# Attention gates of an audio tower layer: running products in place of logarithms, and half 0's routing moved

## The chip, the cores and the metric

One core of a Trainium2 chip runs the whole program once. The metric is the device time of one execution in microseconds (us). Profiles give the span from the first to the last instruction of one execution, and that execution's own device time beside it. Engine names: PE is TensorE, DVE VectorE, ACT ScalarE, POOL GpSimd, SP SyncE (which issues most transfers).

## The reference

The input x is 64 x 5000. One layer does three things:

```
h = einsum('bg,egp->bep', x, weight * mask) + tok_bias     # 64 x 16 x 128, G = 5000
h = h + attn(layernorm(h))
h = h + ffn(layernorm(h))

attn(y):  x = rms_norm(y) * gamma
          q, k, v = split(x @ w_qkv + b_qkv)               # 8 heads of 64
          a = sigmoid(x @ w_a + b_a)
          a_cum = exp(cumsum(log(clip(a, 1e-10, 1))))       # over the 16 tokens of a sample
          q = q * 64**-0.5 * a_cum
          k = k * (1 / max(a_cum, 1e-8))
          out = where(causal, q @ k.T, 0) @ v               # no softmax
          return out @ w_out + b_out
ffn(y):   each token goes to the one expert of 8 with the largest softmax(y @ Ws + bs):
          (gelu(y @ W1[e] + b1[e]) @ W2[e] + b2[e]) * its probability
```

The weight tensor of the first product is 16 x 5000 x 128 in float32, 41 MB.

## The kernel before, in words

**Halves.** The 16 tokens of each sample are cut into half 0 (tokens 0 to 7) and half 1 (tokens 8 to 15); each half has 512 (sample, token) pairs, held as 4 tiles of 128. For each half the weights stream in 20 chunks (`NCH`) of 1 MB through a ring of five slots. DVE multiplies a chunk by the mask in place (`mask_chunk`, L684, or L677 for the first chunk of a half, which holds the last full row tile and the 8 left-over rows), PE multiplies it with x into one PSUM bank (`multiply_chunk`, L1013), and the semaphore `used` gives the slot back to SP for the next chunk. Chunks 0 to 19 are half 0's, 20 to 39 half 1's.

**Attention of half 0 runs between half 1's chunks.** Where a chunk stands between attention steps is written out by hand: `after(stage)` on PE and on DVE takes as many chunks as `PE_AHEAD[stage]` and `DVE_AHEAD[stage]` say, in half 0 only. What is left comes at the end of half 0's pass ("route"). Half 1's attention then runs without a stream.

**One half's pass.** DVE adds the token bias to the sums (`hraw`, L782), takes mean and variance (`moments`, bn_stats L688 and bn_aggr L695), POOL takes the power -0.5 (`scale`, L499), DVE normalises (`xn`, L791), PE transposes (L1065), ACT copies with gamma and a permutation of columns into `xnT` (L549). Then:
- gates: PE multiplies with `wa_sb` (L1074), ACT takes exp(-z) (`gate_sum`, L598), DVE adds 1 and clips (`clip`, L804): this is 1/a. ACT takes its logarithm (`gate_log`, L564), DVE sums it along the tokens with a scan over two head pairs at a time, 1024 columns (`scan`, L818), caps it at 40 (`ginv`, L825), ACT takes exp(-sum) and exp(sum) (L556, L559). In half 1 the last column of half 0's sums is added to the first gate (L816).
- per head pair `hp` of 4: PE makes keys and queries (L1112, L1118), ACT adds their biases (L584, L589), DVE scales them (`scaled_key_query`: `ks` L831, `qs` L836). PE multiplies them (`scores`, L1137), DVE applies the causal mask (`mask_scores`, L858 in half 0: four pieces of 64 x 256 a head pair; L850 in half 1: two of 128 x 512), PE multiplies with the values (`mix`, L1158), ACT copies to `aoT` (L629), PE projects (`project`, L1172).
- values: PE makes them (L1084, L1091), ACT copies them (half 1: two of the eight copies on DVE, `even_values` L865). Half 0's values are also rearranged into `vv_both` for half 1 by two transfers that POOL issues (L513).
- DVE adds the residual (`h1`, L896), PE transposes it, ACT copies, PE makes router logits (L1207); DVE takes moments, POOL the power -0.5 again (L518), DVE finds the expert (L914 to L922), the probability and each token's slot; POOL scatters rows to HBM (`spread_half`, L493).

`keep_clock(n)` runs n matmuls whose result is not used (L1021). After both halves, 15 tiles of sorted rows go through the experts' two products; ACT runs the gelu.

The wait on the queues is by semaphores, so the order on each engine is that of the program text.

Of the kernel before, what the change touches and what calls it, by code (L numbers as in the profile page):

```python
# [37 lines left out]
INV_FLOOR = 1e-8  # L38

EH = E // 2  # L40
GT = G // P
GREM = G - GT * P
TC = 2
# [17 lines left out]
V_DVE = 2  # L61
NCONST = 16
# [9 lines left out]
WARM_NORM = 18  # L72
# [9 lines left out]
def build(nc, x_t, w_main, w_rest, tok_bias, m_main, m_rest, gamma, w_qkv, bq, bk, b_v, w_a, ba, w_out, b_out,  # L82
          w_s, b_s, w1b1, w2, b2, out):
    ctx = ExitStack()
    with ctx:
# [24 lines left out]
        tokb_bc = sb("tokb_bc", [P, 2, NU * D])  # L110
# [8 lines left out]
        keep = sb("keep", [P, P])  # L119
        keep_both = sb("keep_both", [P, 2, GQ])  # L120
        restart = sb("restart", [P, 2 * HTOK], BF16)
        pow_half = sb("pow_half", [P, 4])
# [26 lines left out]
        scale = sb("scale", [P, NU])  # L149
        xnT = sb("xnT", [P, HTOK])  # L150
        gl = sb("gl", [P, HP, HTOK])
        cum = sb("cum", [P, HP, HTOK])
        ginv = sb("ginv", [P, HP, HTOK])
        kraw = sb("kraw", [P, 2, HTOK])
        qraw = sb("qraw", [P, 2, HTOK])
# [4 lines left out]
        vv = sb("vv", [P, NU, INNER])  # L160
# [29 lines left out]
        bias_p = [b[0:3 * NX, 0:2, :].rearrange("p a b -> p (a b)").bitcast(BF16)[:, 0:NBIAS] for b in (gl, cum, ginv)]  # L190
# [10 lines left out]
        fin = ginv[:, 0, :].rearrange("p (a b) -> p a b", a=4)  # L201
        fin0 = ginv[:, 1, :].rearrange("p (a b) -> p a b", a=4)
        dest = sb("dest", [P, TILES], I32)

        bank = [ctx.enter_context(nc.psum_tensor(f"bank{i}", [P, 512], F32)) for i in range(8)]
# [7 lines left out]
        tokb_in = [sem("tokb_in0"), sem("tokb_in1")]  # L213
# [18 lines left out]
        dve_step = sem("dve_step")  # L232
        const_dve = sem("const_dve")
# [3 lines left out]

        raw_done = sem("raw_done")
# [8 lines left out]
        gate_ln = sem("gate_ln")  # L247
        gate_cum = sem("gate_cum")
        gate_cap = sem("gate_cap")
        gate_a = sem("gate_a")  # L250
        gate_inv = sem("gate_inv")
        v_ps = sem("v_ps")
        v_done = sem("v_done")
        v_even_done = sem("v_even_done")
        vv_moved = sem("vv_moved")
        k_ps = sem("k_ps")
        k_raw = sem("k_raw")
        q_raw = sem("q_raw")
# [4 lines left out]
        att_zeroed = sem("att_zeroed")  # L263
# [36 lines left out]
        def rows_of(c):  # L300

            ts = (GT - 1, GT) if c == 0 else range(TC * (c - 1), TC * c)
            return [(t, P if t < GT else GREM) for t in ts]
# [39 lines left out]
        def att_count(i):  # L343

            return 4 * min(i, HP) + 2 * max(i - HP, 0)

        def value_bank(half, u):

            return bank[(2, 3, 1, 0)[u]] if half else bank[2 + u % 2]

        def load_token_bias(engine, half):
            for s in range(2):
                e0 = half * EH + s * NU
                src = tok_bias[e0:e0 + NU, :].rearrange("(a e) d -> a (e d)", a=1)
                engine.dma_start(tokb_bc[s * B:(s + 1) * B, half, :], src.broadcast_to([B, NU * D]))\
                    .then_inc(tokb_in[half], 16)
# [3 lines left out]
        def _(sp):  # L360
            def load_chunk(n):
# [5 lines left out]
                if c == 0:  # L367
                    sp.dma_start(v[:, 0, :, :], w_main[half, :, GT - 1, :, :]).then_inc(s, 16)
                    sp.dma_start(v[0:GREM, 1, :, :], w_rest[half]).then_inc(s, 16)
                else:  # L370
                    t0 = TC * (c - 1)
                    sp.dma_start(v, w_main[half, :, t0:t0 + TC, :, :]).then_inc(s, 16)

            def load_mask(g):
                t0, t1 = MASK_GROUPS[g]
                if g == 0:
                    sp.dma_start(maskt[:, GT - 1, :], m_main[:, GT - 1, :]).then_inc(mask_in[0], 16)
                    sp.dma_start(maskt[0:GREM, GT, :], m_rest).then_inc(mask_in[0], 16)
                sp.dma_start(maskt[:, t0:t1, :], m_main[:, t0:t1, :]).then_inc(mask_in[g], 16)

            for n in range(2 * NCH):
# [12 lines left out]
                if n == NCH + 6:  # L394
                    load_token_bias(sp, 1)
# [27 lines left out]
        def _(pool):  # L423
            count = [0]

            def link(ins):
# [10 lines left out]
            nc.gpsimd.memset(pow_half[:], -0.5).then_inc(const_pool, 1)  # L437
# [4 lines left out]
            link(nc.gpsimd.memset(keep[:], SCALE))  # L442
            v = keep[:].rearrange("p (b e) -> p b e", e=EH)
            link(nc.gpsimd.affine_select(out=v, in_=v, compare_op=ALU.is_ge, fill=0.0, base=0,
                                         pattern=[[-EH, UB], [0, EH]], channel_multiplier=1))
            link(nc.gpsimd.affine_select(out=v, in_=v, compare_op=ALU.is_ge, fill=0.0, base=EH - 1,
                                         pattern=[[EH, UB], [0, EH]], channel_multiplier=-1))
            nc.gpsimd.affine_select(out=keep[:], in_=keep[:], compare_op=ALU.is_ge, fill=0.0, base=0,
                                    pattern=[[1, P]], channel_multiplier=-1).then_inc(const_pool, 1)

# [13 lines left out]
            link(nc.gpsimd.memset(restart[:], 1.0))  # L464
            nc.gpsimd.memset(restart[:].rearrange("p (b e) -> p b e", e=EH)[:, :, 0:1], 0.0).then_inc(const_pool, 1)
# [20 lines left out]
            pool.wait_ge(bias_done, 1)  # L486
            nc.gpsimd.memset(att[:, 0:2, :, :].rearrange("p a b c -> p (a b c)"), 0.0).then_inc(att_zeroed, 1)
# [817 lines left out]
```

## Time and profile before

| | |
|---|---|
| median of 3 runs | 250.9 us (246.63 to 251.55) |
| profiled execution, device time | 250.61 us |
| its span | 248.9 us |
| PE busy | 195.3 us (78%), 1426 matmuls |
| DVE busy | 181.0 us (73%), 301 instructions |
| ACT busy | 65.5 us (26%) |
| POOL busy | 44.1 us (18%) |
| mean granted TensorE clock | 0.957 of full speed |
| moved from HBM | 52.47 MB read, 5.02 MB written |

The stages, by the time line: half 0's stream to 73 us, attention of half 0 between half 1's chunks to 151 us, half 1's normalisation and attention to 191 us, router and scatter to 207 us, experts to 241 us, then the last stores. Busy shares are means over these stages, so the time line is read stage by stage. A row of instructions gives their start, how long the group took, the engine, the line, and in brackets how long the engine had been idle before it and on whom it waited.

### The profile page before, as it was taken

Reading aid. Unit: us, or ns where it says so; the run is one execution under the profiler, and the core shown is the slowest. Engines: PE = TensorE matmul, PEld = TensorE weight load, DVE = VectorE, ACT = ScalarE, POOL = GpSimd, SP = SyncE. Lnnn points to the kernel's source line nnn. Section 1 sums busy time; section 2 is a strip of 40 time slices with the busy share of each in tenths; the row PEclk is TensorE's granted clock in tenths of the full one; section 3 lists DMA queues with packets and bytes.
Section 4 is the critical chain, followed back from the end, with each engine's and each line's share of the span. In section 5 each row is a group of like instructions: output and inputs, shape, how many; then the busy total and the mean of one; then the engine's idle time right before and its main releaser. Section 6 shows DMA issues by size and latency. Waiting matters only on the chain.

```text
span 248.9 us, 3871 instructions
## 1 busy us (share of the span) xinstructions
PE 195.3 (78%) x1426; PEld 97.7 (39%) x1428; DVE 181.0 (73%) x301; ACT 65.5 (26%) x137; POOL 44.1 (18%) x72
## 2 busy tenths in 40 slices
PE   0383953788765999989499989898797596999990
PEld 0010210222212432334346433433486345999980
DVE  0359699999888699995999966568862776666630
ACT  0200000000001573422100000497731304666640
POOL 7600000200003100200000012134000340355442
PEclk9999799999997799999799999999999899999996
DMA  7999999999999629999759899991000013320000
GB/s 182 397 368 415 424 421 420 342 363 388 409 392 423 252 55 374 347 251 396 309 180 354 284 271 216 371 402 57 0 5 0 3 43 68 80 59 12 16 25 0
DMA packets 18587, 58.34 MB, mean 234 GB/s; under 512 B 2710, under 2 KB 11088, under 8 KB 13320
## 3 DMA queue, kind: packets, MB, share of 16 engines
q1 hardware_dynamic: 16048, 54.58, 61.0%
q0 software_dynamic: 1376, 3.17, 4.4%
q10 hardware_dynamic: 1144, 0.35, 0.7%
q8 instruction: 11, 0.18, 0.3%
q14 instruction: 8, 0.07, 0.1%
HBM read 52.47 MB, written 5.02 MB: 231 GB/s over the span
## 4 chain that ended last, share of the span: by engine, by line
PE 33%; DMA 20%; issue 19%; DVE 18%; POOL 5%; SPq 1%; ACT 1%; DVEq 1%; POOLq 0%; ACTq 0%
DMA ring<-in_w_main 14%; PE bank L1013 10%; DVE ring L684 8%; PE bank L1243 6%; PE bank L1230 6%; DMA ring<-in_w_rest 3%; DMA xT<-in_x_t 3%; PE bank L1074 2%; POOL sorted_rows L493 2%; PE bank L1084 2%; PE bank L1158 2%; PE bank L1172 1%; DVE stats L688 1%; PE bank L1112 1%; PE bank L1241 1%
## 5 line engine op out<-in xcount | busy, mean ns | idle before, releaser
L1013 PE MATMUL bank<-ring,xT 128*64 128x512 f32 (+1 forms) x320 | 81.4, 640 | 29.0 <-DVE ring L684 17.4
L684 DVE TENSOR_TENSOR ring<-ring,maskt 128x2048 f32<-128x2048 f32 x38 | 85.9, 2286 | 13.5 <-DMA ring<-in_w_main 13.2
L1013 PEld LDWEIGHTS bank<-ring,xT 128*64 128x64 f32 (+1 forms) x320 | 21.9, 144 | 80.5 <-DVE ring L684 35.7
L549 ACT ACTIVATE xnT<-bank,gamma_sb 128x512 f32<-128x512 f32 x2 | 2.4, 1184 | 75.5 <-PE bank L1065 75.5
L524 POOL DMA_INDIRECT out_tower<-ginv,dest x15 | 16.0, 1068 | 25.5 <-DVE dest L983 13.9
L650 ACT ACTIVATE cum<-bank,att 128x128 f32<-128x128 f32 x60 | 17.1, 369 | 8.4 <-PE bank L1230 8.4
L1230 PE MATMUL bank<-gl,att 128*128 128x128 f32 x120 | 16.1, 277 | 0.6 <-ACT gl L640 0.6
L1230 PEld LDWEIGHTS bank<-gl,att 128*128 128x128 f32 x120 | 14.6, 192 | 1.1 <-ACT gl L640 1.1
L518 POOL TENSOR_TENSOR scale<-tiny,pow_half 128x4 f32<-128x4 f32 x2 | 2.1, 1035 | 67.3 <-DVE tiny L901 67.3
L1021 PE MATMUL bank<-restart,ones_bf 128*128 128x512 bf16 x52 | 13.3, 416 | 0.2
L981 DVE SCALAR_TENSOR_TENSOR ginv<-bank,ks 128x128 f32<-128x128 f32 x15 | 5.3, 351 | 9.4 <-PE bank L1243 9.3
L629 ACT ACTIVATE aoT<-bank 128x512 f32<-128x512 f32 x8 | 4.8, 598 | 26.7 <-PE bank L1158 26.6
L1243 PE MATMUL bank<-cum 128*128 128x128 f32 x80 | 11.6, 288 | 0.0
L1074 PE MATMUL bank<-xnT,wa_sb 128*128 128x512 f32 x16 | 9.5, 726 | 1.8 <-ACT xnT L549 1.8
L677 DVE TENSOR_TENSOR ring<-ring,maskt 128x1024 f32<-128x1024 f32 (+1 forms) x4 | 4.7, 1228 | 8.3 <-DMA maskt<-in_m_main 7.4
L973 DVE COPY att<-ring 128x516 f32 x15 | 6.4, 429 | 5.9 <-issue 5.7
L1243 PEld LDWEIGHTS bank<-cum 128*128 128x128 f32 x80 | 9.7, 191 | 0.7
L1112 PE MATMUL bank<-xnT,wqkv_sb 128*128 128x512 f32 x16 | 9.2, 659 | 0.6 <-ACT vv_both L574 0.6
L818 DVE TENSOR_TENSOR_SCAN cum<-restart,gl 128x1024 f32<-128x1024 bf16 x4 | 9.2, 2289 | 0.3 <-ACT gl L564 0.3
L493 POOL DMA_INDIRECT sorted_rows<-rows,slot_i x8 | 8.4, 1049 | 5.6 <-DVE slot_i L768 3.5
L1172 PE MATMUL bank<-wout_sb,aoT 128*128 128x128 f32 x64 | 8.2, 281 | 0.7 <-ACT aoT L629 0.7
L1158 PE MATMUL bank<-att,vv 128*64 128x128 f32 x64 | 5.1, 310 | 4.5 <-DVE att L858 4.5
(167 smaller groups left out, 246.5 us busy)
## 6 DMA issues: line engine op xcount, KB each, us to landing
ring<-in_w_main SPq DMA_DIRECT2D x38, 1024.0 KB, 8.9
sorted_rows<-zero_row SPq DMA_DIRECT2D x1, 2904.0 KB, 19.0
ring<-in_w1b SPq DMA_DIRECT2D x1, 2064.0 KB, 13.3
ring<-in_w SPq DMA_DIRECT2D x1, 2048.0 KB, 17.8
maskt<-in_m_main SPq DMA_DIRECT2D x3, 512.0 KB, 13.9
xT<-in_x_t SPq DMA_DIRECT2D x1, 1248.0 KB
ring<-in_w_main SPq DMA_DIRECT2D x2, 512.0 KB
vv_both<-vv POOLq DMA_DIRECT2D x2, 512.0 KB, 8.0
```

What stands on the lines that cost most here:

```text
L493: pool.indirect_dma_start(out=sorted_rows, out_offset=bass.IndirectOffsetOnAxis(ap=slot_i[:, t:t + 1], axis=0), in_=rows[:, t, :], in_offs ...
L524: pool.indirect_dma_start(out=out_rows, out_offset=bass.IndirectOffsetOnAxis(ap=dest[:, j:j + 1], axis=0), in_=fin[:, j % 4, :], in_offset ...
L650: nc.scalar.activation(hid[:, j % 2, o], bank[2 + j % 2][:, o], ACT.Gelu, bias=w1_now[:, j % 3, F + c:F + c + 1]).then_inc(hid_done, 1)
L684: nc.vector.tensor_tensor(v, v, m, ALU.mult).then_inc(masked, 1)
L1013: mm = nc.tensor.matmul(sums(half)[s * B:(s + 1) * B, :], xT[0:k, t, :], v[0:k, i, s * NU:(s + 1) * NU, :], start=(t == GT - 1), stop=(t = ...
L1021: nc.tensor.matmul(bank[7][:], ones_bf[:], restart[:, 0:HTOK], start=True, stop=True)
L1074: nc.tensor.matmul(bank[4 + hp][:], wa_sb[:, hp * P:(hp + 1) * P], xnT[:], start=True, stop=True)\
L1112: nc.tensor.matmul(bank[2][:], wqkv_sb[:, INNER + hp * P:INNER + (hp + 1) * P], xnT[:], start=True, stop=True).then_inc(k_ps, 1)
L1158: mm = nc.tensor.matmul(bank[1][odd * DH:(odd + 1) * DH, t], v, att[:, att_slot(i), odd, t], start=True, stop=True, tile_position=(0, odd ...
L1172: mm = nc.tensor.matmul(bank[2][:, u * P:(u + 1) * P], aoT[:, hp, u * P:(u + 1) * P], wout_sb[:, hp, :], start=False, stop=(u == NU - 1 an ...
L1230: mm = nc.tensor.matmul(bank[2 + j % 2][:, c * P:(c + 1) * P], w1v[:, c, :], sxT[:, j % 4, :], start=True, stop=True)
L1243: mm = nc.tensor.matmul(o, hid[:, j % 2, c * P:(c + 1) * P], w2_now[j % 3][:, c * D:(c + 1) * D], start=False, stop=(c == FC - 1))
```

## The change

- Gates: the scan multiplies in place of adding. `clip` still gives 1/a; the scan computes state = min(restart, state) * (1/a), where `restart` is 2^93, and 1 at the first token of a sample. Its result is 1/a_cum. `gate_log`, the cap at 40 and both exponentials over 1024 columns go. DVE takes the reciprocal of the scan's result over 1024 columns (`invert`), twice a half.
- Keys are scaled by the scan's result. Queries are no longer copied by ACT: DVE reads them from PSUM, adds the bias and multiplies with the reciprocal in one instruction (`scaled_query`). PE's query of a pair waits for `q_done` of the pair before it.
- Token bias: a ninth row of the left-over weight rows (`KREM` = 9), with 1 in mask and x. The bias transfers and the DVE addition go; moments are read from PSUM; ACT copies the sums to `hraw`.
- The power -0.5 is taken on ACT as exp(-0.5 * ln), not on POOL, after either norm.
- PE's transposes write permuted columns, ACT's copy to `xnT` reads and writes contiguously.
- Half 0's scores are written packed, 64 x 64 blocks side by side, so that one instruction masks a head pair in either half (128 x 512 in half 0, 128 x 1024 in half 1). `mix` uses 64-column pieces in both halves, with values in `vv_both`, zeroed once. The rearranging transfers go. All value copies are on ACT.
- Half 0's choice of expert, row parts, probability and slots run on DVE behind half 1's `xn`; PE's `ranks(0)` follows half 1's transposes.
- Order and tables: gates 0 and 1 come first on PE, `key` and `query` are separate, `PE_AHEAD` and `DVE_AHEAD` have new numbers, `WARM_NORM` goes from 18 to 12.

```diff
-PE_AHEAD = {"start": 1, "norm": 0, "gates": 4, "values": 2, "first": 1, "pair0": 2, "pair1": 1, "pair2": 3,
-            "pair3": 2, "project": 2}
-DVE_AHEAD = {"start": 1, "norm": 2, "clip0": 1, "scan0": 1, "clip1": 1, "scan1": 2, "first": 2, "pair0": 2,
-             "pair1": 0, "pair2": 3, "pair3": 4, "project": 6}
+PE_AHEAD = {"start": 1, "norm": 0, "gates": 1, "keys": 0, "values": 0, "first": 3, "pair0": 2, "pair1": 1, "pair2": 3,
+            "pair3": 3, "project": 4, "h1T": 2}
+DVE_AHEAD = {"start": 1, "norm": 3, "clip0": 0, "scan0": 0, "clip1": 0, "scan1": 2, "first": 0, "pair0": 2,
+             "pair1": 0, "pair2": 3, "pair3": 6, "project": 3}
...
             for half in range(2):
+                act.wait_ge(stats_done, half + 1)
...
+                nc.scalar.activation(hraw[:].rearrange("p u d -> p (u d)"), sums(half), ACT.Copy).then_inc(raw_done, 1)
+                act.wait_ge(var_done, half + 1)
+                link(nc.scalar.activation(ln_var[:], tiny[:, :, 1], ACT.Ln))
+                nc.scalar.activation(scale[:], ln_var[:], ACT.Exp, scale=-0.5).then_inc(scale_done, 1)
...
-                nc.vector.tensor_tensor(hraw[:].rearrange("p u d -> p (u d)"), sums(half)[:], tokb_bc[:, half, :],
-                                        ALU.add).then_inc(raw_done, 1)
-                dve.wait_ge(raw_done, half + 1)
-                moments(lambda u: hraw[:, u, :], stats)
+                moments(lambda u: sums(half)[:, u * D:(u + 1) * D], stats, mv, half + 1)
...
                 if half:
 
+                    choose(0)
+                    row_parts(0)
                     dve.wait_ge(cnt_ps, 1)
                     tiles_before(region)
                     link(nc.vector.tensor_tensor(region[:], region[:], room[:], ALU.add))
+                    probability(0)
                     slots(0)
...
                     nc.vector.tensor_tensor_scan(cs.rearrange("p c t -> p (c t)"), restart[:],
-                                                 gs.rearrange("p c t -> p (c t)"), 0.0, ALU.mult, ALU.add)\
+                                                 gs.rearrange("p c t -> p (c t)"), 1.0, ALU.min, ALU.mult)\
                         .then_inc(gate_cum, 1)
+
+                def invert(g):
+
                     dve.wait_ge(gate_cum, 2 * half + g + 1)
...
+                    nc.vector.reciprocal(gl[:, 2 * g:2 * g + 2, :], cum[:, 2 * g:2 * g + 2, :]).then_inc(gate_a, 1)
...
+                def scaled_query(hp):
+                    i = half * HP + hp
+                    dve.wait_ge(q_ps, i + 1)
+                    dve.wait_ge(gate_a, 2 * half + hp // 2 + 1)
                     if i >= 2:
                         dve.wait_ge(sim_ps, i - 1)
-                    nc.vector.tensor_tensor(qs[:, i % 2, :], qraw[:, i % 2, :], gl[:, hp, :], ALU.mult).then_inc(q_done, 1)
+                    nc.vector.scalar_tensor_tensor(qs[:, i % 2, :], bank[3], bq_sb[:, hp:hp + 1], gl[:, hp, :],
+                                                   ALU.add, ALU.mult).then_inc(q_done, 1)
...
                 clip(0)
                 after("clip0")
                 scan(0)
                 after("scan0")
+                scaled_key(0)
+                invert(0)
+                scaled_query(0)
                 clip(1)
                 after("clip1")
...
+                scaled_key(1)
                 scan(1)
+                scaled_query(1)
                 after("scan1")
+                invert(1)
                 after("first")
                 for hp in range(HP):
                     mask_scores(hp)
                     if hp + 2 < HP:
-                        scaled_key_query(hp + 2)
+                        scaled_key(hp + 2)
+                        scaled_query(hp + 2)
                     after(f"pair{hp}")
...
                 gates(0)
+                gates(1)
                 pe.wait_ge(wqk_in, 16)
-                keys_queries(0)
-                gates(1)
-                keys_queries(1)
+                key(0)
+                query(0)
                 after("gates")
                 pe.wait_ge(wv_in, 16)
-                for u in range(NU):
-                    values(u)
+                values(0)
+                key(1)
+                values(1)
+                after("keys")
+                values(2)
+                values(3)
                 after("values")
+                query(1)
                 scores(0)
                 after("first")
```

## Rows read from the trace of the kernel before

**Rows 1.** The page's 40 equal slices, 6.2 us each: busy tenths of two engines.
```profile
PE   0383953788765999989499989898797596999990
DVE  0359699999888699995999966568862776666630
```
**Rows 2.** Stretches: us; busy PE, PEld, DVE, ACT, POOL; granted clock; DMA share; GB/s.
```profile
73.00:88.20 15.20, 12.04 (x27) 4.93 (x28) 11.52 (x20) 5.86 (x8) 3.16 (x4) 0.78 0.79 321
88.20:105.00 16.80, 16.80 (x62) 4.81 (x60) 16.73 (x14) 8.68 (x12) 1.26 (x2) 1.00 0.80 280
105.00:120.00 15.00, 12.18 (x146) 5.65 (x144) 12.16 (x12) 3.35 (x5) 0.00 (x0) 1.00 0.98 328
120.00:138.00 18.00, 16.33 (x143) 9.78 (x145) 17.42 (x20) 1.79 (x3) 0.00 (x0) 0.91 0.74 273
138.00:151.20 13.20, 12.51 (x66) 5.06 (x62) 9.99 (x20) 0.83 (x2) 1.03 (x1) 1.00 1.04 267
158.40:191.30 32.90, 29.76 (x465) 17.73 (x465) 19.87 (x28) 19.33 (x28) 5.23 (x5) 1.00 0.32 130
```
**Rows 3.** Groups by line and shape (count, busy us, mean ns, idle before): DVE, what one column costs.
```profile
L677 DVE TENSOR_TENSOR ring<-ring,maskt 128x1024 f32<-128x1024 f32 x2 | 2.5, 1226 | 8.3 <-DMA maskt<-in_m_main 7.4 <-DMA ring<-in_w_rest 0.9
...
L927 DVE RECIPROCAL rows<-esum 128x4 f32<-128x4 f32 x2 | 0.4, 180 | 0.1
...
L935 DVE TENSOR_TENSOR owner_c<-tile_no,last 128x120 f32<-128x120 f32 x1 | 0.3, 282 | 0.0
```
**Rows 4.** The same view, the shortest DVE row.
```profile
L983 DVE TENSOR_SCALAR dest<-ks 128x1 int32<-128x1 f32 x15 | 2.2, 144 | 0.0
```
**Rows 5.** Transfers: out<-in, queue, count, KB each, median us to landing.
```profile
tokb_bc<-in_tok_bias ACTq DMA_DIRECT2D x2, 128.0 KB, 4.9
```
**Rows 6.** Timeline (start, took, engine) from the stream's end to half 1's gates.
```profile
147.55 3.65 PE L1013 MATMUL bank<-ring,xT 128*64 128x512 f32 x16
...
151.79 3.83 PE L1021 MATMUL bank<-restart,ones_bf 128*128 128x512 bf16 x17
...
152.06 0.69 DVE L782 TENSOR_TENSOR hraw<-bank,tokb_bc 128x512 f32<-128x512 f32 x1
...
154.56 1.00 POOL L499 TENSOR_TENSOR scale<-tiny,pow_half 128x4 f32<-128x4 f32 x1 [4.83 <-DVE tiny L788]
...
157.13 1.18 ACT L549 ACTIVATE xnT<-bank,gamma_sb 128x512 f32<-128x512 f32 x1 [6.24 <-PE bank L1065]
...
158.36 1.98 PE L1074 MATMUL bank<-xnT,wa_sb 128*128 128x512 f32 x4 [0.41 <-ACT xnT L549]
```
**Rows 7.** Timeline of half 0's first gates.
```profile
79.48 3.78 PE L1074 MATMUL bank<-xnT,wa_sb 128*128 128x512 f32 x4 [1.37 <-ACT xnT L549]
```
**Rows 8.** Groups by line and shape: steps that the change removes or repeats.
```profile
L858 DVE TENSOR_TENSOR att<-bank,keep 64x256 f32<-64x256 f32 x16 | 6.8, 422 | 0.5
...
L1158 PE MATMUL bank<-att,vv_both 128*64 128x64 f32 x128 | 4.6, 225 | 1.7 <-DVE att L850 1.7
L1084 PE MATMUL bank<-wqkv_sb,xnT 128*128 128x512 f32 x8 | 4.5, 644 | 0.0
...
L825 DVE TENSOR_SCALAR ginv<-cum 128x1024 f32<-128x1024 f32 x4 | 2.8, 694 | 0.1
```
**Rows 9.** Timeline of half 0, the second mix.
```profile
121.67 1.86 PE L1158 MATMUL bank<-att,vv 128*64 128x128 f32 x16 [3.34 <-DVE att L858]
```
**Rows 10.** Timeline of half 1: second scan, last query, residual, second power.
```profile
173.16 2.29 DVE L818 TENSOR_TENSOR_SCAN cum<-restart,gl 128x1024 f32<-128x1024 bf16 x1
...
181.47 0.69 DVE L836 TENSOR_TENSOR qs<-qraw,gl 128x512 f32<-128x512 f32 x1
...
191.40 0.69 DVE L896 TENSOR_TENSOR rows<-rows,bank 128x512 f32<-128x512 f32 x1 [5.98 <-PE bank L1172]
...
193.49 1.06 PE L1207 MATMUL bank<-wc_sb,xnT 128*128 128x8 f32 x8 [0.69 <-ACT xnT L631]
...
194.77 0.19 DVE L914 TENSOR_TENSOR lg<-bank,scale 128x32 f32<-128x32 f32 x1 [1.16 <-POOL scale L518]
```

More of the change, by code:

```diff
@@ L38 @@
 INV_FLOOR = 1e-8
+CUM_CAP = 2.0 ** 93
 EH = E // 2
@@ L42 @@
 GREM = G - GT * P
+KREM = GREM + 1
 TC = 2
@@ L341, in att_slot, with logit_bank, norm_bank @@
             return i % 2 if i < HP else i % 3
-        def att_count(i):
-            return 4 * min(i, HP) + 2 * max(i - HP, 0)
         def value_bank(half, u):
[L349 to L356, printed above, removed]
+            return bank[(0, 1, 6, 7)[u] if half else (1, 6, 7, 1)[u]]
+        def logit_bank(half):
+            return bank[3]
+        def norm_bank(half):
+            return bank[1 if half else 2]
         @block.sync
@@ L507, in _ @@
                                h_rows[half].rearrange("(u c) (e d) -> (c e) u d", c=UB, e=EH)).then_inc(res_in, 16)
-                if half == 0:
-                    pool.wait_ge(v_done, NU)
-                    for s in range(2):
-                        pr = slice(s * GQ, (s + 1) * GQ)
-                        pool.dma_start(vv_both[pr, :, :].rearrange("p (u s) c -> p u s c", s=2)[:, :, s, :], vv[pr, :, :])\
-                            .then_inc(vv_moved, 16)
-                if half:
-                    spread_half(0)
-                pool.wait_ge(var2_done, half + 1)
-                nc.gpsimd.tensor_tensor(scale[:], tiny[:, :, 1], pow_half[:], ALU.pow).then_inc(scale2_done, 1)
             spread_half(1)
@@ L1146, in mix @@
                         all_values_done()
-                        if half:
-                            pe.wait_ge(vv_moved, 32)
                     else:
                         pe.wait_ge(ao_done, i)
-                    pe.wait_ge(att_done, att_count(i + 1))
-                    w = GQ if half else P
-                    for g in range(HTOK // w):
-                        t = slice(g * w, (g + 1) * w)
+                    pe.wait_ge(att_done, i + 1)
+                    for g in range(NT):
+                        t = slice(g * GQ, (g + 1) * GQ)
+                        ta = t if half else slice(g // 2 * GQ, (g // 2 + 1) * GQ)
                         for odd in range(2):
                             h = 2 * hp + odd
-                            v = (vv_both if half else vv)[:, g, h * DH:(h + 1) * DH]
-                            mm = nc.tensor.matmul(bank[1][odd * DH:(odd + 1) * DH, t], v, att[:, att_slot(i), odd, t],
-                                                  start=True, stop=True, tile_position=(0, odd * DH))
+                            mm = nc.tensor.matmul(bank[1][odd * DH:(odd + 1) * DH, t], vv_both[:, g, h * DH:(h + 1) * DH],
+                                                  att[:, att_slot(i), odd, ta], start=True, stop=True,
+                                                  tile_position=(0, odd * DH))
                     mm.then_inc(ao_ps, 1)
@@ L1176, in _ @@
                 gates(0)
+                gates(1)
                 pe.wait_ge(wqk_in, 16)
-                keys_queries(0)
-                gates(1)
-                keys_queries(1)
+                key(0)
+                query(0)
                 after("gates")
                 pe.wait_ge(wv_in, 16)
-                for u in range(NU):
-                    values(u)
+                values(0)
+                key(1)
+                values(1)
+                after("keys")
+                values(2)
+                values(3)
                 after("values")
+                query(1)
                 scores(0)
@@ L1189, in _ @@
                     if hp + 2 < HP:
-                        keys_queries(hp + 2)
+                        key(hp + 2)
+                        query(hp + 2)
                     if hp + 1 < HP:
@@ L1203, in _ @@
                 mm.then_inc(h1T_ps, 1)
+                after("h1T")
                 pe.wait_ge(h1T_done, half + 1)
-                pe.wait_ge(q_raw, HP * (half + 1))
+                pe.wait_ge(q_done, HP * (half + 1))
                 for u in range(NU):
-                    mm = nc.tensor.matmul(bank[3][:, u * NX:(u + 1) * NX], h1T[:, u * P:(u + 1) * P], wc_sb[:],
+                    mm = nc.tensor.matmul(logit_bank(half)[:, u * NX:(u + 1) * NX], h1T[:, u * P:(u + 1) * P], wc_sb[:],
                                           start=True, stop=True)
```

332 lines of the change are left out of this document (147 added, 185 removed).

## The prediction

> **What bounds the kernel now.** I read the page's slices first. In [rows 1] PE and DVE both stand at 8 or 9 tenths from slice 11 to slice 24, where half 0's attention lies between half 1's chunks, so neither has much room there; PE stays high and DVE falls to 5 to 8 tenths afterwards. Then the stretches. From 73 to 151.2 us [rows 2], first five rows PE is busy 12.04 + 16.80 + 12.18 + 16.33 + 12.51 = 69.9 of 78.2 us and DVE 11.52 + 16.73 + 12.16 + 17.42 + 9.99 = 67.8. The transfers move 267 to 328 GB/s, so this stage is bound by the two engines handing work to each other, PE a little ahead. Half 1's attention, 158.4 to 191.3, has DVE busy 19.9 and ACT 19.3 of 32.9 us [rows 2], last row: no engine is full, it is a chain, and whatever is put on it counts whole. So there are three places: the stream with half 0's attention, the turn to half 1, and half 1's chain.
>
> **The one unknown: a reciprocal over 1024 columns (R).** The trace has none of that width. It has one of 4 columns, 180 ns. An ordinary two-input DVE row costs (1226 - 282) / (1024 - 120) = 1.04 ns a column over a fixed 282 - 125 = 157 ns [rows 3]. So four columns of reciprocal cost 180 - 157 = 23 ns, 5.7 ns each, against 4 ns for an ordinary instruction: R = 157 + 1024 x 5.7 = 6.0 us. Below, if the excess is paid once and not per column, R is the 1.23 us of the ordinary 1024-column row. Above, if the fixed part is only the 144 ns of the shortest row [rows 4], it is 36/4 = 9 ns a column, R = 9.4 us. I take 6.0, because the fixed part of 157 is what two rows of other widths give.
>
> The Trainium skill, page "VectorE: DVE Perf Modes", section "First, the fixed hardware budget", says that the reciprocal runs through divide steps with a repeat count of 8. Read as eight cycles a column at the page's 0.96 GHz this would be an estimate of 8.5 us and a little over, and the sum below would end some 8 us later than mine; read as eight stages passed once it would be near the lower bound. The 180 ns row lies between the two, no run here yet shows which.
>
> **Half 0, up to its xnT.** The bias rows save two transfers of 128 KB on ACT's queue [rows 5] in a stretch that is bound by transfers; 0.26 MB at [rows 2]'s best 328 GB/s is at most 0.8 us, I take 0.6. hraw (0.7 us, [rows 6]) leaves the path; its successor on ACT runs beside bn_aggr. POOL's power took 1.00 us [rows 6] and two hand-overs of about 0.1, two small ACT instructions about 0.5. ACT's copy of 1.18 us [rows 6] wrote scattered columns; a contiguous one like the other PSUM copies should take 0.6 to 0.7. PE's scattered PSUM write takes that over: I cost it at nothing, and bound it by the same 0.5 us in each half. Together 0.7 + 0.7 + 0.5 = 1.9 us. So the gates of half 0, at 79.48 before [rows 7], start at 77.0.
>
> **Half 0's attention.** PE's work hardly changes: a mix of 32 pieces of 64 columns costs 4.6 / 4 = 1.15 us [rows 8], and the 16 of 128 that it replaces stream the same columns. DVE loses the caps (2 x 0.69), 4.0 us of masks (16 x 0.42 = 6.8 [rows 8], against four 512-column instructions of 0.69), and hraw: 6.1 us. It gets 2R = 12 more. Net 6 us more on an engine that had 10.4 idle. Where it bites is read off the order. From T = xnT copied, DVE: three chunks (2048 columns, 2.3 us each by the column price) until T+5.7, clip and scan to T+8.7, key 0 to 9.3, reciprocal to 15.3, query 0 to 15.9, clip, key, scan to 19.4, query 1 20.0, two chunks 24.6, second reciprocal 30.6, first mask 31.3. PE meanwhile: gates, key, query, one chunk, four values (4.5 / 4 us each [rows 8] and their bias rows, 1.4) and key 1, some of it at the lower clock (the granted clock was 0.78 in 73 to 88.2, [rows 2]), until T+15.9; query 1, scores 0, three chunks and pair 2's key and query until about T+25.9. Then mix 0 waits for DVE's mask to T+31.3: a stall of 5 us (R - 1), and PE's remaining 39.3 us of work (15 chunks of 3.65 / 2 = 1.83 [rows 6] are 27.5; a key and query 1.7, two scores 1.4, three mixes 3.5, projection and transposes 5.2) with about 1 us of lower clock after the stall ends the stream at T+71.7. Before, it was 151.2 - 79.4 = 71.8; that contained its own stall of 3.34 us [rows 9] and DVE waits on ACT. So the removed waits pay for the reciprocals there and nothing more; the stream ends 2.5 us earlier, all of it from the start. The queues moved past: SP waits for two small DVE memsets before the mask's left-over rows, while DVE has nothing to do before 7 us; POOL loses the two rearranging transfers, and its vv_both memset falls in its idle first part. Query hp on PE now waits on DVE, which holds nothing that another engine is short of.
>
> **The turn to half 1.** Before: stream end 151.2, hraw 152.06, gates 158.36 [rows 6], 7.2 us. After: statistics at once (DVE no longer has the logits chain before them), 1.8 us to the variance, 0.5 on ACT, xn and transposes 1.5, but PE has logits (1.06) and 12 warm matmuls first and holds the transposes to about 3.7 + 0.75, copy 0.7: 5.2. Then `ranks(0)` waits for the expert choice, seven DVE instructions of 0.22 behind xn, and costs 0.5, and four warm matmuls (17 took 3.83 [rows 6]) another 1.0: gates at 6.6 us. The moved routing (twenty instructions of 0.22, 4.4 us on DVE) is hidden only in part; gain 0.6 us. PE's gates stand behind `ranks(0)`, and through them everything.
>
> **Half 1's chain.** From the gates' start: two gates 1.98 [rows 6] and an exponential of 0.7 behind them 2.7, clip 3.4, first gate's product 3.9, scan (2.29, [rows 10]) 6.2, key 0 6.8, R, then query 0.6, clip 0.6, key 0.6, product 0.4, scan 2.3, query 0.65 = 12.0 + R; second R; mask 0 1.2; key and query 1.25; mask 1 1.2; key and query 1.25 = 16.9 + 2R. Before, last query to residual was 191.40 - 181.47 [rows 10] less its own 0.69, 9.1 us, the scores, mixes and projection; masks in between are the same work in one piece. So it ends at 25.8 + 2R against 32.9, that is 2R - 7.1, +4.9 us at 6.0. What it loses is ACT's logarithm and two exponentials a pair of pairs, and `even_values`. Here nothing hides a reciprocal. After it POOL's power goes for ACT's, but the logits' matmuls (193.49 + 1.06) end just before L914 started at 194.77 [rows 10]: 0.2 us gained.
>
> **Sum** against the profiled execution's 250.61 (span 248.9 and 1.7 around it; 0.3 below the median of 250.9): -2.5 - 0.6 + 4.9 - 0.2 = +1.6, **252.2 us**. In general about 3R - 16.4: no change at R = 5.5, 2% slower (+5.0) from 7.1, 2% faster below 3.8. About 2% is what a measurement of this kernel can tell from no change.
>
> **Rivals.**
> - *The reciprocal runs at a column a cycle* (1.23 us). For it: one instruction of 4 columns is thin evidence, and 23 ns may be a start-up. Against: the fixed 157 ns fits every other width. Then mix 0 doesn't stall, PE goes through its work in 67.8 us, -6.4; turn -0.6; chain 2 x 1.23 - 7.1 = -4.6; -0.2: -11.8, 238.8 us. Chance 0.22.
> - *Nine nanoseconds a column* (R = 9.4), slower than before: DVE holds mix 0 for 8 us in half 0 and stands twice in half 1's chain. 3 x 9.4 - 16.4 = +11.8, 262.4 us; it decides from R = 7.1. For it: 144 ns as a fixed part is a measured row [rows 4]. Against: that row writes a single integer column. Chance 0.13. The Trainium skill's count of eight ("VectorE: DVE Perf Modes", "First, the fixed hardware budget") would by my estimate from that page give about 260.
> - *The ring runs dry.* PE takes two chunks between T and T+17, and nine of the 20 masks stand behind pair 3. With five slots 13 chunks have to land in the last 50 us; at 328 GB/s (3.2 us a chunk) they fit, at 273 (3.8 us) the stream ends 2 to 4 us later. 255 to 256 us. Chance 0.07.
> - *Stall absorbed*: DVE's two chunks in front of the second reciprocal overlap PE's three better than my list, so that the stream ends 3 to 5 us earlier: about 248. Chance 0.10.
>
> **How the numbers follow.** Forecast (R 5 to 7) 0.48, its own range 248 to 257. Faster by over 2% (below 245.9): 0.22 and some of the absorbed and central cases, 0.28. Slower (above 255.9): 0.13, half of the dry ring and the upper end of the forecast, 0.25. Within 2%: 0.47. The range for 8 in 10, with half of the fast case and the 9.4 us case outside: 240 to 258.
>
> **What would show it.** RECIPROCAL rows of 128x1024, four of them: near 6.0 us; under 2 or over 7.5 the rivals. Half 0's gates near 77.0. A wait of PE for DVE's first mask of about 5 us in half 0. The stream's last matmul near 148.7. The four matmuls of half 1's gates 6.6 us behind it, with `ranks(0)` waited for. Half 1's residual 38 us behind its gates. If those hold and the time is elsewhere, the fault is in the masks (one instruction over two banks costing more than two) or in the scattered transposes.

## The result, and the profile after

The changed kernel takes 260.49 us (median of 4 runs, 260.18 to 261.01) against 249.47 us (246.63 to 251.55) for the kernel before: ratio 1.048, 95% interval 1.043 to 1.054. That is slower by 4.8%. Some executions of either kernel are disturbed and take some per cent longer at a lower clock; the ratios here and below leave them out, the medians don't. The forecast was 252.2, "about the same", range 240 to 258: wrong.

The page's slices of the changed kernel, 6.45 us each, which answer to [rows 1]:

```profile
PE   0464856787869979399999978969498496999990
DVE  0368699999899999987997887999941677566630
```

DVE now stands at 7 to 9 tenths from slice 6 to slice 29, also in half 1's attention, and PE has holes in it (3 in slice 17, 6 and 4 in slices 27 and 29). The stretches show the same, first the kernel before cut at its own gates and its own residual, then the changed kernel at its own (us; busy PE, PEld, DVE, ACT, POOL; granted clock; DMA share; GB/s). They answer to [rows 2].

```profile
79.50:151.20 71.70, 66.52 (x425) 29.18 (x425) 62.64 (x66) 19.32 (x28) 3.09 (x4) 0.94 0.85 282
158.40:191.40 33.00, 29.76 (x465) 17.73 (x465) 19.87 (x29) 19.33 (x28) 5.23 (x5) 1.00 0.32 130
```

```profile
77.10:152.60 75.50, 67.74 (x482) 28.47 (x482) 69.24 (x47) 13.63 (x23) 0.80 (x1) 0.91 0.73 256
158.60:200.40 41.80, 34.57 (x466) 19.43 (x464) 31.20 (x30) 12.50 (x20) 6.43 (x5) 0.88 0.34 124
```

In half 1 DVE is busy 31.2 us where it was 19.9. PE has one instruction more than before and is busy 4.8 us longer, at a granted clock of 0.88 where it was 1.00. The disputed instruction, by line and shape (the one of four columns that it was extrapolated from [rows 3] still takes 180 ns):

```profile
L832 DVE RECIPROCAL gl<-cum 128x1024 f32<-128x1024 f32 x4 | 26.2, 6544 | 0.0
```

6544 ns, four times. Over the fixed 157 ns that is 6.24 ns a column, against 1.04 for an ordinary instruction. The spans, stage by stage, with the forecast beside them (gates are PE's first gate matmul, the residual is DVE's addition L893; before, they stand in [rows 6, 7, 10]):

| stage | before | after | change | forecast |
|---|---|---|---|---|
| start to half 0's gates | 79.48 | 77.10 | -2.4 | -2.5 |
| gates to the stream's last matmul's end | 71.72 | 75.54 | +3.8 | 0.0 |
| from there to half 1's gates | 7.16 | 5.95 | -1.2 | -0.6 |
| gates to residual | 33.04 | 41.75 | +8.7 | +4.9 |
| residual to the last instruction | 57.5 | 57.7 | +0.2 | -0.2 |
| span | 248.9 | 258.0 | +9.1 | +1.6 |

So two of five stages were misjudged by 4 us each. Here is half 0 in the time line of the changed kernel, PE's lines only (start, took, what; in brackets how long PE had been idle and on whom it waited):

```profile
93.69 2.00 PE L1090 MATMUL bank<-xnT,wqkv_sb 128*128 128x512 f32 x2 [1.46 <-DVE qs L847]
...
109.23 1.98 PE L1130 MATMUL bank<-att,vv_both 128*64 128x64 f32 x32 [4.40 <-DVE att L864]
110.96 5.27 PE L987 MATMUL bank<-ring,xT 128*64 128x512 f32 x16
...
144.89 1.94 PE L987 MATMUL bank<-ring,xT 128*64 128x512 f32 x8 [0.49 <-DVE ring L654]
...
150.70 1.94 PE L987 MATMUL bank<-ring,xT 128*64 128x512 f32 x8 [1.41 <-DVE ring L654]
```

and DVE's, of the same stretch:

```profile
102.00 6.54 DVE L832 RECIPROCAL gl<-cum 128x1024 f32<-128x1024 f32 x1
...
108.46 0.63 DVE L864 TENSOR_TENSOR att<-bank,keep_same 128x512 f32<-128x512 f32 x1
...
148.35 2.29 DVE L654 TENSOR_TENSOR ring<-ring,maskt 128x2048 f32<-128x2048 f32 x1 [1.06 <-DMA ring<-in_w_main]
```

PE waits twice for a reciprocal, 1.46 and 4.40 us. Behind each wait its instructions take longer: a query of 2 matmuls 2.00 us where it takes 1.0 to 1.1 elsewhere, a mix 1.98 where it takes 1.15, two chunks 5.27 where they take 3.65 [rows 6]. Near the end of the stream PE waits 1.9 us more, in two pieces, for chunks that DVE masks late, and DVE had itself waited for their transfers (2.6 us in three pieces between 77 and 152.7 us). Half 1, PE:

```profile
172.84 2.07 PE L1090 MATMUL bank<-xnT,wqkv_sb 128*128 128x512 f32 x2 [2.52 <-DVE qs L847]
...
176.82 2.07 PE L1082 MATMUL bank<-xnT,wqkv_sb 128*128 128x512 f32 x2
178.69 1.25 PE L1090 MATMUL bank<-xnT,wqkv_sb 128*128 128x512 f32 x2
...
184.94 1.15 PE L1130 MATMUL bank<-att,vv_both 128*64 128x64 f32 x32 [3.86 <-DVE att L864]
186.02 2.08 PE L1082 MATMUL bank<-xnT,wqkv_sb 128*128 128x512 f32 x2
```

and behind the last of these, on DVE, the last key:

```profile
188.85 0.69 DVE L838 SCALAR_TENSOR_TENSOR ks<-cum,kraw 128x512 f32<-128x512 f32 x1 [1.67 <-ACT kraw L569]
```

### The profile page after: what moved, and what is told of

It reads as the page before. It is cut to its first block and busy times, and to the rows that moved or that the text cites. A ratio compares the mean times of both kernels' runs of the same rounds, so it can differ in the third digit from the quotient of the medians.

```text
span 258.0 us, 3946 instructions
## 1 busy us (share of the span) xinstructions
PE 200.1 (78%) x1484; PEld 99.6 (39%) x1486; DVE 196.9 (76%) x283; ACT 54.5 (21%) x133; POOL 41.2 (16%) x68
## 5 line engine op out<-in xcount | busy, mean ns | idle before, releaser
L832 DVE RECIPROCAL gl<-cum 128x1024 f32<-128x1024 f32 x4 | 26.2, 6544 | 0.0
L498 POOL DMA_DIRECT2D h_rows<-hraw x4 | 2.4, 608 | 132.8 <-ACT hraw L546 132.8
L510 POOL DMA_INDIRECT out_tower<-kraw,dest x15 | 16.1, 1071 | 25.8 <-DVE dest L957 23.9
L1130 PE MATMUL bank<-att,vv_both 128*64 128x64 f32 x256 | 10.0, 236 | 8.3 <-DVE att L864 8.3
L546 ACT ACTIVATE hraw<-bank 128x512 f32<-128x512 f32 x2 | 1.2, 597 | 67.5 <-DVE stats L658 67.5
L1090 PE MATMUL bank<-xnT,wqkv_sb 128*128 128x512 f32 x16 | 11.2, 788 | 4.0 <-DVE qs L847 4.0
L955 DVE SCALAR_TENSOR_TENSOR kraw<-bank,ks 128x128 f32<-128x128 f32 x15 | 5.3, 351 | 10.1 <-PE bank L1223 10.0
L1130 PEld LDWEIGHTS bank<-att,vv_both 128*64 128x64 f32 x256 | 8.9, 148 | 9.0 <-issue 8.5
L562 ACT ACTIVATE vv_both<-bank 64x512 f32<-64x512 f32 x16 | 9.5, 591 | 6.7 <-PE bank L1061 4.1
L1082 PE MATMUL bank<-xnT,wqkv_sb 128*128 128x512 f32 x16 | 10.7, 756 | 0.0
L569 ACT ACTIVATE kraw<-bank,bk_sb 128x512 f32<-128x512 f32 x8 | 5.5, 685 | 24.5 <-PE bank L1082 24.5
```

The lines of the kernel that those rows point to most:

```text
L510: pool.indirect_dma_start(out=out_rows, out_offset=bass.IndirectOffsetOnAxis(ap=dest[:, j:j + 1], axis=0), in_=fin[:, j % 4, :], in_offset ...
L832: nc.vector.reciprocal(gl[:, 2 * g:2 * g + 2, :], cum[:, 2 * g:2 * g + 2, :]).then_inc(gate_a, 1)
L1082: nc.tensor.matmul(bank[2], wqkv_sb[:, INNER + hp * P:INNER + (hp + 1) * P], xnT[:], start=True, stop=True).then_inc(k_ps, 1)
L1090: nc.tensor.matmul(bank[3], wqkv_sb[:, hp * P:(hp + 1) * P], xnT[:], start=True, stop=True).then_inc(q_ps, 1)
L1130: mm = nc.tensor.matmul(bank[1][odd * DH:(odd + 1) * DH, t], vv_both[:, g, h * DH:(h + 1) * DH], att[:, att_slot(i), odd, ta], start=True, ...
```

## The experiments

The ratios are to the kernel before, run on the same chip beside each experiment (its medians there were 248.9 to 251.5 us). The changed kernel was not run again beside them: where a time below is set against its 260.49 us, the kernel before had moved by up to 2 us in between, so a difference of 2 or 3 us counts only where the stretches of the traces show it too. Each stretch is of one execution. Half 1's stretch with its two reciprocals and the same program took 41.75 us in the changed kernel and 42.7 to 43.0 in e3, e6 and e8; half 0's took 75.5 us there and 75.1 and 75.3 in e2 and e8. The theory after the result: the reciprocals are the whole loss, and what the sum lacked is the time behind PE's waits for them, where the granted clock is lower. The rivals: the new order of chunks made the stream end late, or the moved routing did not pay.

### e1: an ordinary instruction in place of the reciprocal

This kernel leaves out the inversion: its queries are not scaled down, and its output is not the reference's. It serves as a measure of time only.

```diff
-                    nc.vector.reciprocal(gl[...], cum[...]).then_inc(gate_a, 1)
+                    nc.vector.tensor_tensor(gl[...], cum[...], cum[...], ALU.is_equal).then_inc(gate_a, 1)
```

> The changed kernel with each of the four 1024-column reciprocals replaced by an ordinary two-input DVE instruction of the same width (it writes 1, so queries are not scaled down and the output is not the reference's). Theory A (the reciprocals at 6.54 us are the whole loss, in the chain of half 1 and by stalls of PE in half 0): 4 x 5.3 us less on DVE; half 1's chain 10.6 shorter plus about 2.5 of lower granted clock after its two stalls, the stream's end 5 to 6 earlier; about 241 us. Rival B (the new chunk order is what made the stream end late, at 152.6, because nine chunks stand at the end): the stream still ends near 152 and only half 1's chain gains, about 247 us.

Measured: 239.25 us (238.11 to 240.96), ratio 0.962 (0.949 to 0.975). The replacement took 1.22 us. The stretches are cut at the same two events:

```profile
77.20:142.60 65.40, 63.91 (x482) 26.50 (x483) 58.97 (x48) 13.62 (x23) 0.80 (x1) 0.98 0.82 294
148.50:179.20 30.70, 29.89 (x466) 17.45 (x464) 20.58 (x30) 12.50 (x20) 6.55 (x5) 1.00 0.45 169
```

The stream ends at 142.6, not near 152, with the same chunk order, so rival B falls. PE runs the same 482 instructions in 63.9 us where it took 67.7, and waits 1.5 us in all where it waited 7.8. Half 1's stretch is 30.7 us with PE busy for 29.9 of it. Theory A had the sum of 241 nearly right and the parts not: it gave the stream's end 5 to 6 us, and half 0's stretch became 10.2 us shorter, as much as DVE lost there in busy time (69.2 to 59.0); it gave half 1 about 13, and that became 11.1 shorter. Taken together, everything else in the change is a gain: with reciprocals at the price of an ordinary instruction it would be 4% faster than the kernel before.

### e2, e3, e4: logarithm and exponential on ACT in place of the reciprocal, in half 1, in half 0, in both

The cut shows ACT's side, as in e4; DVE leaves its own `invert` out in the same halves.

```diff
-CUM_CAP = 2.0 ** 93
+CUM_CAP = 2.0 ** 50
...
+                def invert(g):
+                    act.wait_ge(gate_cum, 2 * half + g + 1)
+                    gs = gl[:, 2 * g:2 * g + 2, :]
+                    link(nc.scalar.activation(gs, cum[:, 2 * g:2 * g + 2, :], ACT.Ln))
+                    nc.scalar.activation(gs, gs, ACT.Exp, scale=-1.0).then_inc(gate_a, 1)
...
                 key(1)
+                invert(0)
                 values(1)
                 values(2)
                 values(3)
+                invert(1)
```

> Half 1's two reciprocals are replaced by a logarithm and an exponential of -1 times it on ACT (same values; the cap of the running product is lowered from 2^93 to 2^50, which changes nothing that matters). Theory A: the first costs the chain about 2.2 us in place of 6.5, the second is mostly beside the scores; 10 us of 13.1 go, and about 2.5 of lower clock: near 248 us, with the stream's end unchanged at 152.6. Rival C (the chain is bound by PE at lower clock and by the longer order of steps anyway): no more than 6 us gained, 254 or more.

Measured: 250.85 us (249.35 to 252.72), ratio 1.004 (0.997 to 1.010).

> The same replacement in half 0 alone. Theory A: PE's waits of 1.5 and 4.4 us in half 0 and the lower clock after them go, the stream ends about 6 us earlier, near 147; about 254.5 us. Rival B (the order and the five slots of the ring set the stream's end, the stall is only passed on from one to the other): the stream ends at 151 or later, 259 to 260 us.

Measured: 252.80 us (252.31 to 255.16), ratio 1.018 (1.005 to 1.031).

> The replacement in both halves. Theory A: the two gains add, 242 to 243 us, below the kernel before. Rival B: near 248, half 1's gain alone.

Measured: 241.55 us (241.43 to 241.85), ratio 0.970 (0.960 to 0.979).

Half 1's stretch in e2, half 0's in e3, and half 0's in e2, where the reciprocals are still there:

```profile
159.40:191.60 32.20, 30.20 (x466) 17.34 (x464) 18.24 (x28) 16.50 (x24) 6.70 (x5) 1.00 0.37 149
```
```profile
77.10:144.10 67.00, 64.17 (x482) 26.37 (x482) 56.40 (x45) 17.64 (x27) 0.80 (x1) 0.98 0.81 288
```
```profile
78.30:153.40 75.10, 65.45 (x482) 27.50 (x482) 69.36 (x47) 13.62 (x23) 0.80 (x1) 0.95 0.74 261
```

Each half gains where its own reciprocals were: half 1's chain goes from 41.8 to 32.2 us with the granted clock back at 1.00, half 0's stretch from 75.5 to 67.0. Measured on the medians half 1's part is worth 9.6 us and half 0's 7.7, together 17.3, and both at once give 18.9. Theory A's numbers (248, 254.5, 242 to 243) are met within 3 us; half 0's part was larger than it said (6), half 1's smaller (12.5). Rivals B and C fall.

The third row says something else. Half 0's program in e2 is that of the changed kernel, yet PE was busy 65.45 us and not 67.74, at a granted clock of 0.95 and not 0.91 (its wait at query 1 was 1.26 us and the query behind it took 1.13, where the changed kernel has 1.46 and 2.00). The stretch was only 0.4 us shorter: PE waited longer instead. So in half 0 the lower clock was for the most part hidden.

### e5: unused matmuls in PE's waits

```diff
+                        keep_clock(16 if half else 18, 1)      # ahead of the first mix
...
+                if half:
+                    pe.wait_ge(v_done, NT + 2)
+                    keep_clock(10, 0)                           # ahead of the second query
                 query(1)
```

> The changed kernel with unused matmuls put where PE stands waiting for a reciprocal: 18 ahead of half 0's first mix, 10 ahead of half 1's second query and 16 ahead of half 1's first mix, each filling most of the wait and no more. Theory A' (half of what was missed is TensorE's lower granted clock behind each of those waits: 0.91 and 0.88 in the two stretches, with PE 3.6 and 4.4 us longer busy than in the kernels without the reciprocals): half 1's chain 2 to 4 us shorter, the stream's end 1 to 2 us earlier, 255 to 257.5 us, granted clock of half 1's stretch near 1. Rival D (DVE is last at every step, so PE's clock is hidden): 260.5 and the same spans.

Measured: 257.73 us (257.16 to 257.93), ratio 1.033 (1.022 to 1.044). The two stretches:

```profile
78.10:152.30 74.20, 68.77 (x500) 28.32 (x501) 69.12 (x47) 13.62 (x23) 0.80 (x1) 0.97 0.74 264
158.20:198.50 40.30, 36.20 (x492) 19.76 (x490) 31.08 (x30) 12.50 (x20) 6.40 (x5) 1.00 0.31 122
```

The reciprocals are all still there, DVE is as busy as before, and 2.8 us are back with nothing changed but what PE does while it waits: 1.3 us in half 0's stretch and 1.5 us in half 1's (2.5 or more against e3, e6 and e8), where the granted clock is 1.00 again (0.88 without them). No run of e5 is above 257.93 and none of the changed kernel below 260.18; the intervals of the two ratios (1.022 to 1.044 and 1.043 to 1.054) touch. In half 0 the stretch gave back less than PE's 3.0 us of busy time (68.77 less 4.06 of unused matmuls, against 67.74), since its waits for late chunks behind the first mix grew from 1.9 to 2.9 us. One line of half 0 shows it, the mix behind the filled wait:

```profile
105.21 4.06 PE L995 MATMUL bank<-restart,ones_bf 128*128 128x512 bf16 x18
110.01 1.15 PE L1131 MATMUL bank<-att,vv_both 128*64 128x64 f32 x32 [0.74 <-DVE att L864]
```

1.15 us where it took 1.98. Rival D falls. But 257.7 is still 3% slower than before: the clock is a part of the loss, the smaller one.

### e6: one of PE's chunks two steps earlier

```diff
-PE_AHEAD = {..., "gates": 1, ..., "first": 3, "pair0": 2, ...}
+PE_AHEAD = {..., "gates": 2, ..., "first": 3, "pair0": 1, ...}
```

> The changed kernel with one of PE's chunks taken two steps earlier (two behind the gates, one behind pair 0), where PE waits 1.5 us for query 0 and 4.4 us for the mask. Theory A (in half 0 DVE's work, 69 of 75 us, sets the end, PE's wait is only where the slack stands): the end of the stream moves by less than 1 us, 259.5 to 260.5. Rival E (PE's stall counts by itself, and slots given back earlier let the transfers run on): 1.8 to 3 us faster, 258.

Measured: 262.67 us (261.93 to 263.33), ratio 1.052 (1.041 to 1.064): slower by 2.2 us on the medians, which neither expectation had. By the ratios alone (1.041 to 1.064 against the changed kernel's 1.043 to 1.054) the two can't be told apart; half 0's stretch can, 77.9 us against 75.1 to 75.5. PE's time line:

```profile
99.85 1.94 PE L987 MATMUL bank<-ring,xT 128*64 128x512 f32 x8 [2.26 <-DVE ring L654]
...
109.16 1.15 PE L1130 MATMUL bank<-att,vv_both 128*64 128x64 f32 x32 [2.62 <-DVE att L864]
...
112.52 3.68 PE L987 MATMUL bank<-ring,xT 128*64 128x512 f32 x8 [2.21 <-DVE ring L654]
```

The 4.4 us wait at the mix is down to 2.6, but PE now waits 2.26 us ahead of it and 2.21 us behind it for chunks that DVE has not masked: DVE is the late one in this stretch in both orders, and the added waits come with their own slow instructions (3.68 us for a chunk of 1.94). Rival E falls; theory A was right that DVE sets this stretch and wrong that the order is free.

### e7, e9, e10, e11: making use of it

e7 is e4 with the second clip and the second key ahead of the first query on DVE:

```diff
                 scaled_key(0)
                 invert(0)
-                scaled_query(0)
                 clip(1)
-                after("clip1")
                 scaled_key(1)
+                scaled_query(0)
+                after("clip1")
                 scan(1)
```

> The kernel with logarithm and exponential on ACT in both halves, and on DVE the second clip and the second key moved ahead of the first query, to lie beside ACT's 2.1 us. In the run without that order DVE stood 8.8 us in all on ACT's exponential. Theory: half 1's chain 1 to 2 us shorter, the stream's end up to 1 us earlier, 239 to 240.5 us. Rival: the second key needs ACT's kraw, which comes later than the exponential in half 0, so only half 1 gains: 240.5 to 241.5.

Measured: 239.88 us (238.15 to 240.34), ratio 0.960 (0.949 to 0.971); run again as e11 240.20 us (239.79 to 242.98), ratio 0.971 (0.948 to 0.994). This is the fastest kernel of the study that computes the reference's result, 3 to 4% faster than the one before. It gained about 1.5 us on e4, as the theory's range had it, but nearly all in half 1, as the rival said (half 1's stretch 31.8 to 30.7 us, half 0's 67.3 and 67.5), whose stretch is now PE's:

```profile
150.50:181.20 30.70, 29.85 (x466) 17.37 (x464) 18.35 (x28) 16.41 (x24) 7.11 (x5) 1.00 0.41 159
```

> The version with clip and key early once more, beside the two with other tables: 239 to 240.5 us.

e9 and e10 are e7 with one and with two chunks moved from the end of the stream to the gates, in both tables:

> The best version so far (logarithm and exponential on ACT, clip and key early) with one chunk moved from the end of the stream to the gates: PE two behind the gates, three behind the last projection; DVE one behind the second clip, two behind the residual. Theory: PE is busy from 77 to 137 us without a gap, and only then waits 3.3 us for late chunks; a slot given back earlier lets the transfers run in 90 to 105 us, where they moved 192 GB/s, and 1 to 2 us of those waits go: 238 to 239 us. Rival: DVE's masks then come later for query 0 and PE waits there instead: 240 to 242.

> The same with two chunks moved from the end to the gates and the values. Theory: all of the 3.3 us of waits at the end go, 237 to 238.5 us. Rival: the second clip's two chunks (4.6 us) stand ahead of the second scan and delay query 2 and the mask: 240 to 243.

Measured: 240.87 us (239.69 to 242.03), ratio 0.972 (0.955 to 0.989), and 242.79 us (241.76 to 246.02), ratio 0.977 (0.958 to 0.996). e9 can't be told from e7; e10's median is 2.6 us above e11's with overlapping intervals, and one run at 246.0 makes part of that. No gain, against both theories; the times lie in the rivals' ranges, whose mechanism was not looked for. What holds the last chunks back there was not looked into further.

### e8: half 0's choice of expert back ahead of half 1's statistics

```diff
+                if half:
+                    choose(0)
+                    row_parts(0)
+                    probability(0)
                 dve.wait_ge(used, NCH * (half + 1))
                 moments(lambda u: sums(half)[:, u * D:(u + 1) * D], stats, mv, half + 1)
...
                 if half:
+                    ranks(0)                                    # PE, ahead of its warm matmuls
```

> The changed kernel with half 0's choice of expert, row parts and probability back ahead of half 1's statistics, and ranks(0) ahead of the warm matmuls, as before the change; tiles and slots stay behind xn. Theory: 2.4 us of DVE move onto the path from the stream's end, and 0.5 to 1.9 us of PE's wait for the choice leave it; the turn from the stream's end to half 1's gates goes from 6.0 to 7 or 7.5 us, 261.5 to 262 us. Rival (the moved routing costs as much as it saves, since PE's gates wait for it): 260 to 260.7.

Measured: 263.91 us (263.54 to 264.62), ratio 1.059 (1.048 to 1.070), 3.4 us slower than the changed kernel on the medians. DVE's and PE's lines of the turn:

```profile
153.67 0.19 DVE L757 TENSOR_TENSOR lg<-bank,scale 128x32 f32<-128x32 f32 x1 [1.69 <-PE bank L1187]
...
155.50 4.31 PE L995 MATMUL bank<-restart,ones_bf 128*128 128x512 bf16 x12
...
155.96 0.89 DVE L657 BATCH_NORM_STATS2 stats<-bank 128x6 f32<-128x128 f32 x4
...
161.02 1.55 PE L1049 MATMUL bank<-xnT,wa_sb 128*128 128x512 f32 x3
```

The stream still ends at 152.6, but the statistics, which start at 152.68 in the changed kernel, start at 155.96, and the gates at 161.02 in place of 158.59: 2.4 us. Ahead of them DVE had to wait 1.69 us for the logits besides its eleven instructions, which the expectation left out: the turn took 8.4 us where it said 7 to 7.5. The rest of the 3.4 us lies in half 1's stretch, whose program is unchanged (42.7 against 41.75 us). The rival falls. So the moved routing is worth about 2.5 us here.

## Why the prediction was wrong, point by point

1. **Start of half 0.** Right: gates at 77.10, forecast 77.0. ACT's two small instructions, the contiguous copy and PE's permuted write cost what was written. To a tenth it is luck: in the other traces, whose program is the same up to there, these gates start between 76.5 and 78.3 us.
2. **The reciprocal's size.** 6.0 forecast, 6.54 measured, so a row of four columns did carry the slope (6.24 ns a column, 5.7 read off). The rival of a column a cycle falls, and so does that of nine nanoseconds. The Trainium skill, page "VectorE: DVE Perf Modes", section "First, the fixed hardware budget", gives the divide steps a repeat count of 8. By that page's clock of 0.96 GHz the row is 6.24 x 0.96 = 6.0 cycles a column, so the count read as eight cycles a column, or as one, does not fit; the measurement decides.
3. **Half 0's attention, a failed step.** "PE's remaining 39.3 us of work with about 1 us of lower clock after the stall ends the stream at T+71.7". Up to the first mask the list held: DVE works without a gap and ends the mask at T+32.0, forecast 31.3 (the two reciprocals at 6.54 alone would have made it 1.1 later). The wait was 4.40 us where 5 was forecast, because PE came later than T+25.9: it had waited 1.46 us at query 1, which the list had at nothing, and ran slowly behind it. That cost nothing by itself, since DVE set the start of the mix. What failed is the part behind the stall, 40.3 us in the forecast and 43.4 measured (109.23 to 152.64). There the mix and two chunks took 2.45 us more than at the full clock where 1 was written, and 1.9 us of waits for late chunks were not in the list at all. The list went by PE's work alone, with nothing for DVE's masks and the transfers that they wait for. Against e3, whose first mix starts at T+25.8, the reciprocals cost this stretch 8.5 us: the mix 6.4 later and 2.1 behind it. The two causes behind the stall don't simply add: with the clock kept up in e5 that part took 42.3 us, 1.2 less, and the waits for chunks in it rose to 2.9.
4. **The turn.** Right in sign, 5.95 us where 6.6 was forecast; e8 shows that the moved routing is worth about 2.5 us, more than the whole gain of 1.2 in this stage, since the logits' matmuls now stand behind the last chunks and would delay it.
5. **Half 1's chain, the other failed step.** "So it ends at 25.8 + 2R", 37.8 us; measured 41.75. Of the 3.9 missing 1.1 is R's size. Up to the end of the second mask DVE's list holds within 0.2 us. Then DVE waits 1.67 us for the last key, whose matmuls PE ran in 2.08 us at the lower clock and late, and from the end of the last query to the residual it takes 9.9 us, where 8.9 was put in (the text says 9.1, which would make it 26.0 + 2R). e5 gives 1.5 of this 2.9 back, so that much is the lower clock; the other 1.4 is still there in its trace, 0.6 of it waiting for that key and 0.8 behind the last query. With R at 1.22 the formula gives 28.2 and e1 took 30.7, with PE busy 29.9 of it: there PE's own work is the floor, and a chain summed over DVE alone cannot see it. So the two reciprocals were not quite all exposed: 41.8 against 30.7 is 11.1 us for 10.6 us of DVE time, clock included.
6. **The rivals.** "A column a cycle" was priced at 238.8 us, and e1, which makes it so, took 239.25: luck, since its errors in the two halves cancel (the stream 2.5 us earlier than its 67.8, the chain 2.4 later). *The ring runs dry* was true in its mechanism and not in its condition: PE's 1.9 us of waits at the end are waits for masks that stood behind transfers. They are there without the reciprocals too (1.2 us in e1, 1.8 behind the mix in e3), so the reciprocals are not their cause; that the new order of the chunks is, was not shown.
7. **The sum's slope.** 3R - 16.4 at R = 6.54 gives +3.2 us; measured +9.1. Between R = 1.22 and 6.54 the spans of e1 and of the changed kernel are 236.6 and 258.0: 4.0 us for each microsecond of R, not 3. The prediction wrote the stall in half 0 as R - 1, though both of the half's reciprocals stand ahead of the first mask in its own list: the mask ends at 19.3 + 2R and PE is there at 25.9, so the stall grows by two for each microsecond of R once R is over 3.3. At 6.0 the two ways agree within half a microsecond, at 6.54 they are 1 us apart. Of the difference from the forecast 1.6 us is R's size by the sum's own slope; most of the rest is what stands *behind* the stalls.

So R was nearly right, and the stalls were where the prediction put them. The step that failed is the pricing of what comes after a stall: the rest of half 0 by PE's work alone with 1 us for the clock, half 1's, up to the last query, by DVE's alone with nothing for the clock. The runs showed 3.1 us more behind the first mix (2.45 us of slower instructions, 1.9 of waits for late chunks), and 2.9 us more at the end of half 1's chain, 1.5 of them by a granted clock of 0.88.

## What to carry to other kernels

Before a width is extrapolated from a narrow row, compare its price per column with that of an ordinary instruction; here four columns told the order of size of a thousand (5.7 ns a column read, 6.24 measured), and 2 x 1024 columns on a chain should have been enough to look for another engine. A wait put on TensorE can cost its length and also the slower instructions behind it: price both from rows at the lower clock, and see whether another engine hides the second, as DVE and the transfers did in half 0 and not in half 1. Filling the wait with matmuls, as in e5, shows which. A chain summed on one engine needs the other engines' busy time beside it as a floor. When a duration is unknown, count how many times it stands ahead of each wait: that is the slope.

## What was not expected of the hardware

- A DVE reciprocal costs 6.24 ns a column (6544 ns for 1024), six times an ordinary one; logarithm and exponential on ACT do the same in 1.05 + 1.06 us, and gave 18.9 us back in four places.
- PE's granted clock stood at 0.88 over 42 us in which it waited twice, 2.5 and 3.9 us, and at 1.00 when those waits were filled. A pair of 512-column matmuls took 2.07 us at the lower of its two levels, 1.2 GHz, and 1.02 to 1.12 at 2.4 GHz.
